# A state-space mixer: recurrence and decay factors in two halves, with the next input product between them

## The chip, the cores and the metric

The kernel runs on one core of a Trainium2 chip. The time is the device time of one launch in microseconds. Three runs of the kernel before took 2179.75 to 2182.02 us, the median is 2180.03 us.

## The reference

4 sequences of 1024 tokens, width 128, go through four layers, each with a residual and a layer norm behind it: attention with 16 heads, a gated feed-forward part, a state-space mixer, and a feed-forward part with weights rounded to -1, 0 and 1. The change lies in the mixer. Per token l, channel d (256) and state n (16) it computes

```
dt = softplus(dt_lr @ dt_proj_w.T + dt_proj_b)
A = -exp(A_log)
dA = exp(dt[l, d] * A[d, n])
dBx = dt[l, d] * x_conv[l, d] * B_ssm[l, n]
h[l] = dA[l] * h[l - 1] + dBx[l]              # h[-1] = 0
y[l, d] = sum over n of h[l, d, n] * C_ssm[l, n]  (+ x_conv * D_param)
out = (y * silu(z)) @ out_proj_w.T
```

with dt_lr, B_ssm and C_ssm projected from x_conv, and x_conv a causal convolution of the input over four tokens followed by silu.

## The kernel before

The four layers are four blocks, one after the other; `state_space` is the third. Channels lie on the 128 partitions in NB = 2 blocks (c), tokens along the free axis. A step s is one batch b, one block c and one state n, over all 1024 tokens. There are 32 steps for each batch, 128 in all. Within a batch k = 0 to 31; c changes at k = 16.

Each engine runs its own list of instructions, written out in order; semaphores join them. For a step s:
- TensorE, `spread_b(s)` (L1457): the row of B_ssm of state n is spread over the partitions into PSUM `m_pb`. It waits until the product of step s-1 has read `m_pb`.
- VectorE, `inputs(s)` (L1576): the input product `m_px = m_pb * m_dtx`. `m_px` has three buffers.
- ScalarE, `step(s)` (L1276): the decay factors, `m_pa = exp(m_dt * A)`, into PSUM. There is one `m_pa`, so it waits for the recurrence of step s-1.
- VectorE, `scan(s)` (L1586): the recurrence, one tensor_tensor_scan over 1024 tokens from `m_pa` and `m_px` into one of three buffers `m_hs`, starting from 0.
- GpSimd, `read_out(s)` (L1248): `m_hc = m_hs * m_cs`, where `m_cs` is the row of C_ssm, spread by a DMA of SyncE's queue (`readout`, L1189, four buffers).
- TensorE, `add_up(s)` (L1467): adds `m_hc` to the sum over n in PSUM `m_py`, two steps behind.

VectorE's list for step s is: `inputs(s + 1)`, work for the batch before (`behind`, L1612: k = 2, 6, 7, 8, 10), `gated(b, 0)` at k = 18, work for the batch to come (`ahead`, L1606: k = 2, 3, 17, 18), `scan(s)`.

ScalarE's list is: `step(s)`, then `ahead(b + 1, k)` (L1342): copies of the transposed tokens at k = 1 and 2, the convolution's silu for the two blocks at k = 9 and 13, copies of the projection at 16 and 17, the softplus of block 0 at 20 to 22 and of block 1 at 23 to 25 (three parts with two passes each), the gate of the two blocks at 27 and 29. The silu passes need another function table, so a table load stands before and behind them.

TensorE's list is: `spread_b(s + 2)`, `add_up(s - 2)`, `mix` of the batch before at k = 4 and 5, then `ahead(b + 1, k)` (L1479): transposes at 0 and 1, convolution of block 0 at 6 and 7, of block 1 at 10 and 11, projection at 14 and 15, widening products of dt at 19 and 21, gate products at 24 and 28. GpSimd's list is `read_out(s)`, then a power at k = 9 (for the normalisation that VectorE does at k = 10), and the softplus's rounding corrections at k = 22 to 29, one pass a step. ScalarE's softplus part 0 of block 1 (k = 23) rewrites `m_ex`, so it waits for GpSimd's first correction of block 0 (k = 22).

BANK is 512 columns, HALVES is 2, and `half_of(h)` is the slice of half h.

Of the kernel before, what the change touches and what calls it, by code (L numbers as in the profile page):

```python
# [12 lines left out]
ALU = mybir.AluOpType  # L13
ACT = mybir.ActivationFunctionType
# [6 lines left out]
BANK = 512  # L21
# [1019 lines left out]
def state_space(nc, y_d, w_proj, taps, conv, w_x, w_dt, a_log, w_out, sel, ident, z_d, following):  # L1041
# [18 lines left out]
    with ExitStack() as ctx:  # L1060
# [50 lines left out]
        def half_of(h):  # L1111
            return slice(h * BANK, (h + 1) * BANK)
# [112 lines left out]
        @block.gpsimd  # L1225
        def _(pool):
            def power(b):
                pool.wait_ge(chain, 4 * (b + 1))
                pool.tensor_tensor(rstd[:, :], ve[:, :], mhalf[:, :], ALU.pow).then_inc(pow_done, 1)

            def softplus(b, c, part):

                i = NB * b + c
                at = b % 2
                if part == 0:
                    pool.wait_ge(soft, SOFT * i + 6)
                    pool.tensor_tensor(tq[:, :], ex[:, :], tq[:, :], ALU.subtract).then_inc(round_ok, 1)
                elif part == 1:
                    pool.wait_ge(round_ok, 3 * (i - 1) + 1)
                    pool.tensor_tensor(dtx[:, at, c, :], dtx[:, at, c, :], tq[:, :], ALU.add).then_inc(round_ok, 1)  # L1240
                elif part == 2:
                    pool.wait_ge(round_ok, 3 * (i - 1) + 2)
                    pool.tensor_tensor(dt[:, at, c, :], dt[:, at, c, :], dtx[:, at, c, :], ALU.add).then_inc(round_ok, 1)
                else:
                    pool.wait_ge(round_ok, 3 * (i - 1) + 3)
                    pool.tensor_tensor(dtx[:, at, c, :], dt[:, at, c, :], xc[:, at, c, :], ALU.mult).then_inc(dtx_ok[c], 1)

            def read_out(s):  # L1248
                pool.wait_ge(scan_done, s + 1)
                pool.wait_ge(cs_in[s % CS], 16 * (s // CS + 1))  # L1250
                if s >= HC:
                    pool.wait_ge(y_acc, s - HC + 1)
                pool.tensor_tensor(hc[:, s % HC, :], hs[:, s % HS, :], cs[:, s % CS, :], ALU.mult).then_inc(hc_done, 1)  # L1253

            pool.memset(mhalf[:, :], -0.5).then_inc(mh_ok, 1)
            pool.wait_ge(mh_ok, 1)
            pool.wait_ge(sel_in, 16)
            for k in range(2):
                pool.sem_inc(held, 1)
                pool.tensor_scalar(sl[:, k * CTX:(k + 1) * CTX], sel_raw[:, k, :], 1.0, 1.0, ALU.mult, ALU.mult).then_inc(sel_ok, 1)  # L1260
            for part in range(4):
                softplus(0, 1, part)
            for b in range(BATCH):
                for k in range(STEPS):
                    read_out(STEPS * b + k)
                    if b > 0 and k == 9:
                        power(b - 1)
                    if b + 1 < BATCH and 22 <= k < 26:
                        softplus(b + 1, 0, k - 22)
                    if b + 1 < BATCH and 26 <= k < 30:  # L1270
                        softplus(b + 1, 1, k - 26)
            power(BATCH - 1)

        @block.scalar
        def _(act):
            def step(s):  # L1276
                b, c, n = s // STEPS, (s % STEPS) // NS, s % NS
                if n == 0:
                    act.wait_ge(dtx_ok[c], b + 1)
                if s:  # L1280
                    act.wait_ge(scan_done, s)
                act.activation(pa[:, :], dt[:, b % 2, c, :], ACT.Exp, scale=av[:, c * NS + n:c * NS + n + 1]).then_inc(a_done, 1)  # L1282

            def tokens_hi(b, half):
                act.wait_ge(tr_done, HALVES * b + half + 1)
# [26 lines left out]
            def softplus(b, c, part):  # L1312
# [13 lines left out]
                elif part == 1:  # L1326
                    act.wait_ge(soft, SOFT * i + 1)
                    act.activation(ex[:, :], ex[:, :], ACT.Exp, scale=-1.0).then_inc(soft, 1)
                    if b >= 2:
                        act.wait_ge(a_done, STEPS * (b - 2) + NS * (c + 1))  # L1330
                    act.wait_ge(soft, SOFT * i + 3)
                    act.activation(dt[:, at, c, :], ex[:, :], ACT.Ln, bias=1.0).then_inc(soft, 1)
                else:
# [41 lines left out]
            act.wait_ge(set_ok, 5)  # L1375
            for b in range(BATCH):
                for k in range(STEPS):
                    step(STEPS * b + k)
                    if b + 1 < BATCH:
                        ahead(b + 1, k)  # L1380

        @block.tensor
        def _(pe):
# [143 lines left out]
        def _(dve):  # L1527
# [48 lines left out]
            def inputs(s):  # L1576
# [3 lines left out]
                if s % NS == 0:  # L1580
                    dve.wait_ge(dtx_ok[c], b + 1)
                if s >= PX:
                    dve.wait_ge(scan_done, s - PX + 1)
                dve.tensor_tensor(px[:, s % PX, :], pb[:, :], dtx[:, b % 2, c, :], ALU.mult).then_inc(px_done, 1)  # L1584

            def scan(s):  # L1586
                dve.wait_ge(px_done, s + 1)
                dve.wait_ge(a_done, s + 1)
                if s >= HS:
                    dve.wait_ge(hc_done, s - HS + 1)  # L1590
                dve.tensor_tensor_scan(hs[:, s % HS, :], pa[:, :], px[:, s % PX, :], 0.0, ALU.mult, ALU.add).then_inc(scan_done, 1)  # L1591

            def softplus(b, c):

# [52 lines left out]
            for b in range(BATCH):  # L1647
                for k in range(STEPS):
                    s = STEPS * b + k
                    if s + 1 < TOTAL:  # L1650
                        inputs(s + 1)
                    if b > 0:
# [2 lines left out]
                        gated(b, 0)  # L1655
                    if b + 1 < BATCH:
                        ahead(b + 1, k)
                    scan(s)
            last = BATCH - 1
            gated(last, 1)  # L1660
            for half in range(HALVES):
# [389 lines left out]
```

## Time and profile before

| | |
|---|---|
| median of the runs | 2180.03 us |
| profiled execution | 2179.6 us |
| its span | 2177.8 us |
| granted TensorE clock, mean | 0.956 of full speed |
| TensorE busy | 1940.9 us (89%) |
| VectorE busy | 1387.3 us (64%) |
| GpSimd busy | 1290.7 us (59%) |
| ScalarE busy | 928.9 us (43%) |

The profile is of one execution. A row of a timeline has the start, the duration, the engine (PE is TensorE, PEld its weight load, DVE VectorE, ACT ScalarE, POOL GpSimd), the line of the kernel, what is written and read, a count where rows are merged, and in brackets how long the engine was idle before it and what released it. "issue" stands where the profile shows no releaser. The recurrences run from 1545.8 us to 2059.4 us of the span. An instruction's reported end can lie after the start of the next one on its engine.

### The profile page before, as it was taken

Reading aid. Unit: us, or ns where it says so; the run is one execution under the profiler, and the core shown is the slowest. Engines: PE = TensorE matmul, PEld = TensorE weight load, DVE = VectorE, ACT = ScalarE, POOL = GpSimd, SP = SyncE. Lnnn points to the kernel's source line nnn. Section 1 sums busy time; section 2 is a strip of 40 time slices with the busy share of each in tenths; the row PEclk is TensorE's granted clock in tenths of the full one; section 3 lists DMA queues with packets and bytes.
Section 4 is the critical chain, followed back from the end, with each engine's and each line's share of the span. In section 5 each row is a group of like instructions: output and inputs, shape, how many; then the busy total and the mean of one; then the engine's idle time right before and its main releaser. Section 6 shows DMA issues by size and latency. Waiting matters only on the chain. (4 is left out here: it accounts for less than half of the span.)

```text
span 2177.8 us, 32780 instructions
## 1 busy us (share of the span) xinstructions
PE 1940.9 (89%) x11122; PEld 1168.7 (54%) x11122; DVE 1387.3 (64%) x1740; ACT 928.9 (43%) x1128; POOL 1290.7 (59%) x847
## 2 busy tenths in 40 slices
PE   6999999999999999999969999995787878876747
PEld 3555555555555555555547888873443434333347
DVE  5656666666566665665624445442698889899875
ACT  2455454554544545545432222223555463552231
POOL 1777777777777777777742222220569586685552
PEclk9999999999999999999979999996699999999975
DMA  2211011010110110101111121102233433333210
GB/s 91 98 44 44 29 43 46 31 43 34 43 43 29 43 46 32 43 29 48 54 61 44 53 91 48 53 5 99 105 136 128 140 123 135 137 135 135 97 58 30
DMA packets 49427, 148.39 MB, mean 68 GB/s; under 512 B 6176, under 2 KB 7328, under 8 KB 47968
## 3 DMA queue, kind: packets, MB, share of 16 engines
q1 hardware_dynamic: 49376, 147.74, 19.3%
q8 instruction: 28, 0.46, 0.1%
q14 instruction: 23, 0.19, 0.0%
HBM read 124.39 MB, written 23.33 MB: 68 GB/s over the span
## 5 line engine op out<-in xcount | busy, mean ns | idle before, releaser
L315 POOL TENSOR_TENSOR a_acc<-a_acc,a_e 128x1024 f32<-128x1024 f32 (+3 forms) x256 | 502.8, 1964 | 88.4 <-ACT a_e L373 76.4
L373 ACT ACTIVATE a_e<-a_ps 128x1024 f32<-128x1024 f32 (+3 forms) x384 | 346.1, 918 | 338.5 <-PE a_ps L489 184.3
L1253 POOL TENSOR_TENSOR m_hc<-m_hs,m_cs 128x1024 f32<-128x1024 f32 x128 | 302.8, 2369 | 153.8 <-DVE m_hs L1591 142.7
L504 PE MATMUL a_po<-a_e,a_v 128*64 128x512 f32 (+3 forms) x1536 | 334.6, 549 | 0.7 <-ACT a_e L373 0.5
L1591 DVE TENSOR_TENSOR_SCAN m_hs<-m_pa,m_px 128x1024 f32<-128x1024 f32 x128 | 292.9, 2288 | 34.4 <-issue 21.3
L575 DVE TENSOR_REDUCE a_part<-a_ps 128x2 f32<-128x1024 f32 (+3 forms) x256 | 252.2, 1017 | 55.0 <-PE a_ps L458 54.9
L315 POOL TENSOR_TENSOR a_acc<-a_e 128x1024 f32<-128x1024 f32 x64 | 153.5, 2398 | 225.4 <-ACT a_e L373 225.4
L1282 ACT ACTIVATE m_pa<-m_dt,m_av 128x1024 f32<-128x1024 f32 x128 | 143.2, 1119 | 265.5 <-DVE m_hs L1591 265.3
L1476 PE MATMUL m_py<-m_hc,m_idf 128*128 128x512 f32 x512 | 248.8, 609 | 8.4 <-POOL m_hc L1253 8.0
L1464 PE MATMUL m_pb<-m_xs,m_sl 128*128 128x512 f32 x256 | 100.2, 474 | 101.5 <-DVE m_px L1584 100.9
L504 PEld LDWEIGHTS a_po<-a_e,a_v 128*64 128x64 f32 x1536 | 95.8, 136 | 166.9 <-issue 109.8
L483 PE MATMUL a_ps<-a_qh,a_kh 64*128 64x512 f32 (+3 forms) x768 | 168.1, 434 | 5.3 <-DVE a_xl L551 5.2
L575 DVE TENSOR_REDUCE a_nmc<-a_ps 128x2 f32<-128x1024 f32 x128 | 155.9, 1219 | 13.0 <-PE a_ps L458 12.9
L1584 DVE TENSOR_TENSOR m_px<-m_pb,m_dtx 128x1024 f32<-128x1024 f32 x128 | 153.5, 1200 | 13.1 <-PE m_pb L1464 13.1
L772 POOL TENSOR_SCALAR f_ah<-f_act 128x512 fp32r<-128x512 f32 x96 | 68.3, 712 | 146.7 <-ACT f_act L827 118.4
L1476 PEld LDWEIGHTS m_py<-m_hc,m_idf 128*128 128x128 f32 x512 | 99.0, 195 | 94.3 <-issue 69.3
L489 PE MATMUL a_ps<-a_mx,a_onr 64*128 64x512 f32 (+3 forms) x768 | 143.1, 367 | 0.0
L487 PE MATMUL a_ps<-a_qh,a_kl 64*128 64x512 f32 (+3 forms) x768 | 142.9, 367 | 0.0
L485 PE MATMUL a_ps<-a_ql,a_kh 64*128 64x512 f32 (+3 forms) x768 | 142.5, 366 | 0.0
L1464 PEld LDWEIGHTS m_pb<-m_xs,m_sl 128*128 128x128 f32 x256 | 42.5, 199 | 181.5 <-DVE m_px L1584 172.0
L458 PE MATMUL a_ps<-a_kh,a_qh 64*128 64x512 f32 (+3 forms) x768 | 137.8, 422 | 1.5 <-ACT a_qh L355 0.8
L970 DVE TENSOR_TENSOR f_al<-f_act,f_ah 128x512 fp32r<-128x512 f32 x96 | 66.2, 690 | 107.2 <-POOL f_ah L772 107.2
(198 smaller groups left out, 3554.6 us busy)
## 6 DMA issues: line engine op xcount, KB each, us to landing
m_cs<-readout_rows SPq DMA_DIRECT2D x128, 512.0 KB, 3.6
a_xb<-in_xT SPq DMA_DIRECT2D x32, 512.0 KB, 4.0
attended<-a_ots SPq DMA_DIRECT2D x64, 256.0 KB, 2.0
f_ot<-attended SPq DMA_DIRECT2D x8, 2048.0 KB, 7.9
a_w<-in_wpk SPq DMA_DIRECT2D x32, 257.0 KB, 2.7
a_e<-in_xT SPq DMA_DIRECT2D x4, 512.0 KB, 8.7
f_xt<-in_x_tok SPq DMA_DIRECT2D x8, 256.0 KB, 7.7
f_raw<-in_w_hid SPq DMA_DIRECT2D x2, 1024.0 KB, 8.6
```

The lines of the kernel that those rows point to most:

```text
L315: pool.tensor_tensor(acc[:, c, :, lo:BANK], before[:, :, lo:BANK], e[:, slot, :, lo:BANK], ALU.add).then_inc(add_done, 1)
L373: act.activation(e[:, slot, :, lo:BANK], ps[:, at, :, lo:BANK], ACT.Exp).then_inc(s_free, 1)
L483: pe.matmul(ps[:, at, h, lo:BANK], kh[rows, slot, keys], qh[rows, slot, queries], start=True, stop=False)
L487: pe.matmul(ps[:, at, h, lo:BANK], kl[rows, slot, keys], qh[rows, slot, queries], start=False, stop=False)
L489: m = pe.matmul(ps[:, at, h, lo:BANK], onr[rows, :], mx[rows, queries], start=False, stop=not diag)
L504: m = pe.matmul(po[h * DK:(h + 1) * DK, lo:BANK], v[:, slot, j, h * DK:(h + 1) * DK], e[:, exp_no(0, c, j) % ESLOTS, h, lo:BANK], start=(j ...
L575: dve.tensor_reduce(dst, pm[:, :, 0:width], AX.X, ALU.max, negate=True).then_inc(mx_free, 1)
L1253: pool.tensor_tensor(hc[:, s % HC, :], hs[:, s % HS, :], cs[:, s % CS, :], ALU.mult).then_inc(hc_done, 1)
L1282: act.activation(pa[:, :], dt[:, b % 2, c, :], ACT.Exp, scale=av[:, c * NS + n:c * NS + n + 1]).then_inc(a_done, 1)
L1476: m = pe.matmul(py[:, half_of(half)], idf[:, :], hc[:, s % HC, half_of(half)], start=False, stop=(n == NS - 1))
L1584: dve.tensor_tensor(px[:, s % PX, :], pb[:, :], dtx[:, b % 2, c, :], ALU.mult).then_inc(px_done, 1)
L1591: dve.tensor_tensor_scan(hs[:, s % HS, :], pa[:, :], px[:, s % PX, :], 0.0, ALU.mult, ALU.add).then_inc(scan_done, 1)
```

## The change

The recurrence and the decay factors are done in two halves of 512 columns. The second half of a recurrence starts from the last column of the first half. VectorE's list becomes: `scan(s, 0)`, `inputs(s + 1)`, the work for other batches, `scan(s, 1)`. ScalarE's becomes: `step(s, 0)`, `ahead(b + 1, k)`, `step(s, 1)`; a half waits for the same half of the recurrence of step s-1. The semaphores `m_scan_done` and `m_a_done` now count halves, and their waits elsewhere are adapted: `read_out`, `inputs` and the softplus wait for whole steps as before. TensorE's and SyncE's lists are untouched, and so is the order of GpSimd's.

```diff
@@ gpsimd
             def read_out(s):
-                pool.wait_ge(scan_done, s + 1)
+                pool.wait_ge(scan_done, HALVES * (s + 1))
@@ scalar
-            def step(s):
+            def step(s, half):
                 b, c, n = s // STEPS, (s % STEPS) // NS, s % NS
-                if n == 0:
+                if n == 0 and half == 0:
                     act.wait_ge(dtx_ok[c], b + 1)
                 if s:
-                    act.wait_ge(scan_done, s)
-                act.activation(pa[:, :], dt[:, b % 2, c, :], ACT.Exp, scale=av[:, c * NS + n:c * NS + n + 1]).then_inc(a_done, 1)
+                    act.wait_ge(scan_done, HALVES * (s - 1) + half + 1)
+                act.activation(pa[:, half_of(half)], dt[:, b % 2, c, half_of(half)], ACT.Exp,
+                               scale=av[:, c * NS + n:c * NS + n + 1]).then_inc(a_done, 1)
...
                 for k in range(STEPS):
-                    step(STEPS * b + k)
+                    step(STEPS * b + k, 0)
                     if b + 1 < BATCH:
                         ahead(b + 1, k)
+                    step(STEPS * b + k, 1)
@@ vector
                 if s >= PX:
-                    dve.wait_ge(scan_done, s - PX + 1)
+                    dve.wait_ge(scan_done, HALVES * (s - PX + 1))
                 dve.tensor_tensor(px[:, s % PX, :], pb[:, :], dtx[:, b % 2, c, :], ALU.mult).then_inc(px_done, 1)
 
-            def scan(s):
-                dve.wait_ge(px_done, s + 1)
-                dve.wait_ge(a_done, s + 1)
-                if s >= HS:
-                    dve.wait_ge(hc_done, s - HS + 1)
-                dve.tensor_tensor_scan(hs[:, s % HS, :], pa[:, :], px[:, s % PX, :], 0.0, ALU.mult, ALU.add).then_inc(scan_done, 1)
+            def scan(s, half):
+                cols = half_of(half)
+                dve.wait_ge(a_done, HALVES * s + half + 1)
+                if half == 0:
+                    dve.wait_ge(px_done, s + 1)
+                    if s >= HS:
+                        dve.wait_ge(hc_done, s - HS + 1)
+                    carried = 0.0
+                else:
+                    dve.wait_ge(scan_done, HALVES * s + 1)
+                    carried = hs[:, s % HS, BANK - 1:BANK]
+                dve.tensor_tensor_scan(hs[:, s % HS, cols], pa[:, cols], px[:, s % PX, cols], carried, ALU.mult,
+                                       ALU.add).then_inc(scan_done, 1)
@@
                     s = STEPS * b + k
+                    scan(s, 0)
                     if s + 1 < TOTAL:
                         inputs(s + 1)
...
                     if b + 1 < BATCH:
                         ahead(b + 1, k)
-                    scan(s)
+                    scan(s, 1)
```

## Rows read from the trace of the kernel before

**Rows 1.** Busy time of each engine in the mixer's second batch (PE, PEld, DVE, ACT, POOL).

```profile
1671.00:1806.00 135.00, 107.28 (x319) 54.63 (x319) 121.56 (x98) 66.02 (x62) 97.50 (x43) 0.99 0.38 133
```

**Rows 2.** Waits of VectorE, 1542 to 2062 us: total, times, longest.

```profile
DVE m_hs L1591 <- issue: 21.3, 11, 3.4
DVE m_px L1584 <- PE m_pb L1464: 13.1, 5, 8.7
DVE m_y L1573 <- POOL m_rstd L1229: 8.9, 3, 3.0
```

**Rows 3.** Timeline of VectorE over a plain step.

```profile
1563.38 1.20 DVE L1584 TENSOR_TENSOR m_px<-m_pb,m_dtx 128x1024 f32<-128x1024 f32 x1
1564.71 2.29 DVE L1591 TENSOR_TENSOR_SCAN m_hs<-m_pa,m_px 128x1024 f32<-128x1024 f32 x1
1566.91 1.20 DVE L1584 TENSOR_TENSOR m_px<-m_pb,m_dtx 128x1024 f32<-128x1024 f32 x1
```

**Rows 4.** Timeline of VectorE where other work stands ahead of the recurrence.

```profile
1552.69 0.68 DVE L1531 TENSOR_TENSOR m_xl<-m_pr,m_xh 128x512 fp32r<-128x512 f32 x1
1553.28 2.28 DVE L1591 TENSOR_TENSOR_SCAN m_hs<-m_pa,m_px 128x1024 f32<-128x1024 f32 x1
```

**Rows 5.** VectorE without and with a column operand: duration in ns, min/median/max.

```profile
L970 DVE TENSOR_TENSOR f_al<-f_act,f_ah x96: 676/692/695, 1142.8 to 1467.1; 128x512 fp32r<-128x512 f32 x96
L979 DVE SCALAR_TENSOR_TENSOR f_act<-f_pu,f_sc,f_gate x32: 740/746/752, 1140.8 to 1435.4; 128x512 f32<-128x512 f32 x32
```

**Rows 6.** ScalarE's groups by shape, 1543 to 2062 us: busy us, mean ns.

```profile
L1340 ACT ACTIVATE m_tq<-m_tq 128x1024 f32<-128x1024 f32 x6 | 6.3, 1057 | 0.2
L1307 ACT ACTIVATE m_xs<-m_pr 64x512 fp32r<-64x512 f32 x6 | 3.5, 583 | 0.1
```

**Rows 7.** Timeline of TensorE, spread products around the convolution of steps 6 and 7.

```profile
1568.17 0.73 PE L1464 MATMUL m_pb<-m_xs,m_sl 128*128 128x512 f32 x2 [1.07 <-DVE m_px L1584]
...
1578.22 0.63 PE L1464 MATMUL m_pb<-m_xs,m_sl 128*128 128x512 f32 x2
```

**Rows 8.** Timelines of VectorE and TensorE, steps 19 and 20, first batch.

```profile
1617.91 1.20 DVE L1584 TENSOR_TENSOR m_px<-m_pb,m_dtx 128x1024 f32<-128x1024 f32 x1
1622.15 0.40 PE L1441 MATMUL m_pr<-m_xs,m_wdl 128*128 128x512 f32 x1
```

**Rows 9.** Timelines of GpSimd, ScalarE and VectorE, steps 22 to 24, first batch.

```profile
1632.20 2.36 POOL L1253 TENSOR_TENSOR m_hc<-m_hs,m_cs 128x1024 f32<-128x1024 f32 x1 [1.14 <-PE m_py L1476]
1636.97 1.11 ACT L1322 ACTIVATE m_ex<-m_pr,m_cv 128x1024 f32<-128x1024 f32 x1 [3.69 <-POOL m_tq L1237]
1638.98 1.12 ACT L1282 ACTIVATE m_pa<-m_dt,m_av 128x1024 f32<-128x1024 f32 x1
1640.18 2.29 DVE L1591 TENSOR_TENSOR_SCAN m_hs<-m_pa,m_px 128x1024 f32<-128x1024 f32 x1 [3.41 <-issue]
```

**Rows 10.** Timelines of VectorE, TensorE and ScalarE, steps 28 and 29, first batch.

```profile
1652.98 1.20 DVE L1584 TENSOR_TENSOR m_px<-m_pb,m_dtx 128x1024 f32<-128x1024 f32 x1
1655.55 2.29 DVE L1591 TENSOR_TENSOR_SCAN m_hs<-m_pa,m_px 128x1024 f32<-128x1024 f32 x1 [1.36 <-issue]
1657.70 0.40 PE L1422 MATMUL m_pr<-m_xh,m_wzl 128*128 128x512 f32 x1
1659.01 1.28 ACT L1301 ACT_TABLE_LOAD   x1
1660.30 1.02 ACT L1301 ACTIVATE m_sz<-m_pr 128x1024 f32<-128x1024 f32 x1
```

**Rows 11.** Timeline of TensorE, start of the second batch.

```profile
1672.77 1.98 PE L1476 MATMUL m_py<-m_hc,m_idf 128*128 128x512 f32 x4 [1.20 <-POOL m_hc L1253]
1674.59 0.60 PE L1390 MATMUL m_pr<-m_idf,m_xt 128*128 128x128 f32 x4
```

**Rows 12.** Timeline of VectorE, the last recurrence.

```profile
2057.11 2.29 DVE L1591 TENSOR_TENSOR_SCAN m_hs<-m_pa,m_px 128x1024 f32<-128x1024 f32 x1 [1.24 <-ACT m_pa L1282]
```

**Rows 13.** Timeline of TensorE behind the longest wait of VectorE.

```profile
1643.64 1.22 PE L1464 MATMUL m_pb<-m_xs,m_sl 128*128 128x512 f32 x2 [2.83 <-DVE m_px L1584]
```

More of the change, by code:

```diff
@@ L1329, in softplus @@
                     if b >= 2:
-                        act.wait_ge(a_done, STEPS * (b - 2) + NS * (c + 1))
+                        act.wait_ge(a_done, HALVES * (STEPS * (b - 2) + NS * (c + 1)))
                     act.wait_ge(soft, SOFT * i + 3)
```

## The prediction

> **What bounds the kernel now.** I read the page first: its busy shares put TensorE highest (89%), but that is a mean over attention, two feed-forward parts and the mixer, and only the mixer is edited. The busy times by stage came next, to see which engine fills the mixer; then VectorE's waits there; then the timelines of VectorE, ScalarE, GpSimd and TensorE side by side.
>
> In the mixer's second batch (135 us) VectorE is busy for 121.56 us and TensorE for 107.28, the others far less [rows 1]. VectorE runs all 128 steps in one queue, so the mixer lasts as long as that queue. Its idle time is small [rows 2]: 21.3 us in 11 waits marked "issue", ahead of the recurrence; 13.1 us for TensorE's product, of which the 8.7 us of the start stay as they are; and three waits of 3.0 us for GpSimd's power. The 11 are 3.41, 1.36 and 1.36 us in each of the first three batches (18.4 us), and 1.46 and 1.45 us in the second and third. At each of them ScalarE's decay factors end 0.1 us before the recurrence starts (1638.98 + 1.12 against 1640.18 [rows 9]): they are ScalarE's lateness.
>
> The whole batch is 133 us, 32 steps. A plain step takes 3.53 us: the input product starts at 1563.38, the recurrence at 1564.71, the next product at 1566.91 [rows 3]. So the recurrence holds VectorE for 2.20 us and the product for 1.33. Where another instruction stands behind the product, that one starts 1.12 us after it: the 0.21 us between is the price of a recurrence that waits for the product just ahead of it. A 512-column instruction holds VectorE for 0.59 us [rows 4], against the 1.12 for 1024 columns: 0.53 of data and 0.06 fixed.
>
> **The change, part by part.**
>
> *Plain steps.* Half a recurrence is (2.20 - 0.06) / 2 + 0.06 = 1.13 us. The second half takes its start value from a column; a VectorE instruction with such an operand lasts 746 ns where one without lasts 692 [rows 5], so I take 1.19. No instruction now waits for its direct predecessor, so the product is 1.12. The step is 1.13 + 1.12 + 1.19 = 3.44 us, 0.09 less. The bounds: 0.15 less if the column is free, and 0.04 more if each half carries a whole instruction's duration beyond its data (about 0.13 us by the 1200 ns product). In a step that has other VectorE work behind the product the 0.21 us was hidden already, so it gains nothing and pays 0.12. Of the 128 steps 26 are such (4, 8, 8 and 6 by batch). Of the 102 plain ones nine are left out for now. 93 x -0.09 = -8.4 us; 26 x 0.12 = +3.1 us.
>
> The Trainium skill (VectorE: DVE Perf Modes, the section on the TRN2 errata) gives an fp32 tensor_tensor (N + 151) / 0.96 ns and calls the fixed part a cost that small tiles pay per tile. The durations here agree (692 ns for 512 columns), the distances between starts don't (0.59 us). By the rule, 128 added instructions cost 0.157 us each, 20 us in place of the 8 us that 0.06 each make; the fourth rival below works the same thing out from rows.
>
> *Waits of VectorE that shrink.* The normalisation of the batch before (step 10) waits 3.0 us for a power that GpSimd starts behind the readout of step 9. The first half of step 10 now runs in that wait: 3 x -1.13 = -3.4 us. The last recurrence waits 1.24 us for its factors, with nothing to run meanwhile [rows 12]; its first half now has its factors early: -1.1 us beyond the plain gain. At the start, the first half needs no second product: -0.4 us.
>
> *TensorE-bound steps.* In the first batch the convolution makes two pairs of steps TensorE-bound (6 and 7, 10 and 11): from one spread product to that of two steps later it needs 10.05 us [rows 7], which the change leaves. So steps 6 to 14 gain nothing. In steps 9 and 13 ScalarE gates the convolution; its second half of factors is queued behind that, which I work out as 0.25 us a time: +0.5 us.
>
> *ScalarE's queue, the part that decides.* Every step's ScalarE order is now: first half, the next batch's job for this step, second half. I count from the start of the first half of the recurrence of the step before: without a wait that step's halves start at 0 and 2.25, its product at 1.13, and this step's first half at 3.44. This step's first half of factors may start at 1.26 (1.21 for the recurrence's half, 0.05 to be seen) and clears ScalarE by 1.86. Half of a factor instruction is 1.12 - (1.06 - 0.58) = 0.64 us [rows 6, 9], 0.70 with its semaphore. VectorE wants the second half at 3.44 + 2.25 = 5.69, so the job must be over by 4.99. Before, the factors were done ahead of the job and a whole recurrence and a product lay between it and the next need. And a job's TensorE and GpSimd inputs hang on the previous step's product or readout, which have not moved ahead as ScalarE has. What waits behind the job: the second half, hence VectorE, hence everything.
> - Step 20 (softplus of block 0): TensorE ends the widening product 3.44 us after the previous step's input product ended (1617.91 + 1.20 to 1622.55) [rows 8]. That end is now at 2.33, so the job starts at 5.8, takes 2.0 for two passes and the second half is ready at 8.5: VectorE waits 2.8 us where it waited for nothing. +2.8.
> - Step 23 (softplus of block 1): it waits until GpSimd has done the readout of step 22 and one subtraction. From readout to the job's start is 4.77 us (1632.20 to 1636.97) [rows 9]. So the second half is ready 0.07 + 4.77 + 2.01 + 0.70 = 7.55 after the end of step 22, and VectorE wants it at 2.2: 5.3 us for 3.41. +1.9.
> - Step 27 (gate of block 0): table, pass and table are 1.29 + 1.04 + 1.30 = 3.63 us [rows 10]; 1.86 + 3.63 + 0.70 = 6.2, a wait of 0.5 for 1.36. -0.9.
> - Step 29 (gate of block 1): its product leaves TensorE 3.92 us after the previous step's input product (1652.98 + 1.20 to 1658.10) [rows 10], now 6.25. Pass, table and half add 1.04 + 1.30 + 0.70: ready at 9.3, a wait of 3.6 for 1.36. +2.2.
> - Steps 21, 22, 24, 25 (two passes, 2.1 us), 16 and 17 (two copies, 1.2 us) fit. Step 13 in batches 2 and 3: 1.55 for 1.46, +0.1.
> - Step 1 of batches 2 and 3: it copies transposes that end 2.42 us after the start of the product ahead of them [rows 11], which itself waits for GpSimd. With TensorE undelayed the wait is 1.0; GpSimd, now a softplus job later relative to VectorE, makes it 1.5. +1.5.
>
> Steps 20 to 29 make +6.0 us for each of three batches, 18.0; step 1 twice, +3.0; step 13, +0.2: together +21.2 us.
>
> GpSimd's own queue holds: readout and softplus alternate at 2.32 us apart through steps 22 to 29 and stay just ahead of the recurrence's need (about 1 us at step 31), helped by the longer waits. No DMA is moved; a readout row is fetched once per whole step as before.
>
> *Sum.* -8.4 + 3.1 - 3.4 - 1.1 - 0.4 + 0.5 + 21.2 = +11.5 us. The profiled execution took 2179.6 us, 0.4 under the median of the runs, so the forecast is 2191 us.
>
> **The rivals.** What a measurement can tell from no change is 0.2%, 4.4 us.
> 1. *The halves are cheap.* If the column costs nothing, the step saves 0.15 and all of the sum falls by 128 x 0.06 = 7.7 us: 2183.5, no change that can be told. For it: nothing here shows a recurrence with a column. Against: the 54 ns of [rows 5].
> 2. *Faster.* ScalarE reaches its job half a step earlier and the softplus and gate inputs are in time after all, because TensorE serves them sooner than the 3.44 and 3.92 us. Then only the gains stand: with the costs of the column about -10 us, 2170. It decides from the point where the four waits grow by less than 3.2 us a batch in place of 6.0. Against it: the inputs hang on the product of VectorE's own queue.
> 3. *Longer waits.* TensorE stands idle through each long wait and its clock may drop: after the 3.41 us wait, with TensorE idle for 2.83, the next spread product took 1.22 us [rows 13] where others take 0.73. If that hits the widening and the transposes, about 1 us more at steps 1 and 29: 2195, inside the forecast's own range.
> 4. *Dear halves.* With 0.13 fixed in place of 0.06, 128 x 0.07 = 9 us more: 2200.
>
> That the change does not do what it says: the first half of the next recurrence could in principle wait for the readout's buffer; three buffers leave a whole step, so no.
>
> **How the numbers follow.** Forecast with the third, 2186 to 2197: 0.64. Dear halves: 0.11. Cheap halves, within 0.2%: 0.14. Faster: 0.11. So slower by over 0.2% has 0.75, within it 0.14, faster 0.11. The range for 8 in 10 takes in the cheap halves and the dear ones: 2182 to 2201.
>
> **What would show it.** Plain steps 3.44 us apart between like halves; half recurrences starting 1.13 and 1.19 us before what follows; VectorE idle ahead of the second half at steps 20 (2.8), 23 (5.3), 29 (3.6) and 27 (0.5), all released by ScalarE; the wait for the power at 1.8; a mixer longer by about 11 us and nothing moved outside it. The forecast is wrong if step 20 shows no wait, or if a plain step is not under 3.53 us.

## The result and the profile after

The changed kernel took 2205.6 us (median of 5 runs, 2204.5 to 2207.4) against 2180.75 us for the kernel before (5 runs), a ratio of 1.0116 with a 95% interval of 1.0102 to 1.013. It is slower by 25 us. The forecast was 2191, with a range of 2182 to 2201: the sign was right, and less than half of the loss was foreseen.

The profiled execution of the kernel after took 2207.4 us, its span is 2205.6, so from profile to profile 27.8 us came in. From the first product's start to the last recurrence's end, the mixer took 543.9 us for 517.2: 26.7 us more. The other 1.1 us lie outside: the first product starts 0.84 us later, but the last VectorE instruction of the layer before it was already 0.89 us later (1482.21 for 1481.32).

The busy groups of the page (line, engine, operation, count, busy us, mean ns, idle before and its releaser):

```profile
L1282 ACT ACTIVATE m_pa<-m_dt,m_av 128x512 f32<-128x512 f32 x256 | 173.2, 687 | 193.7 <-DVE m_hs L1599 193.5
L1599 DVE TENSOR_TENSOR_SCAN m_hs<-m_pa,m_hs,m_px 128x512 f32<-128x512 f32 x128 | 163.1, 1275 | 50.9 <-ACT m_pa L1282 50.6
L1599 DVE TENSOR_TENSOR_SCAN m_hs<-m_pa,m_px 128x512 f32<-128x512 f32 x128 | 153.1, 1196 | 1.0 <-ACT m_pa L1282 1.0
```

Every second half (the one that reads a column of `m_hs`) lasts 79 ns more than a first half, and nearly all idle time of the recurrence, 50.9 us, stands ahead of second halves. The waits of VectorE in the mixer, 1542 to 2090 us, answer to [rows 2]:

```profile
DVE m_hs L1599 <- ACT m_pa L1282: 51.6, 24, 5.4
DVE m_px L1586 <- PE m_pb L1466: 19.1, 11, 8.7
DVE m_y L1575 <- POOL m_rstd L1229: 5.5, 3, 1.9
```

Waits for ScalarE went from 21.3 to 51.6 us and those for TensorE's spread product from 13.1 to 19.1; only the wait for the power shrank, by the 3.4 us that were forecast. A plain step, VectorE's timeline, against [rows 3]:

```profile
2025.05 1.20 DVE L1599 TENSOR_TENSOR_SCAN m_hs<-m_pa,m_px 128x512 f32<-128x512 f32 x1
2026.16 1.20 DVE L1586 TENSOR_TENSOR m_px<-m_pb,m_dtx 128x1024 f32<-128x1024 f32 x1
2027.28 1.27 DVE L1599 TENSOR_TENSOR_SCAN m_hs<-m_pa,m_hs,m_px 128x512 f32<-128x512 f32 x1
2028.47 1.20 DVE L1599 TENSOR_TENSOR_SCAN m_hs<-m_pa,m_px 128x512 f32<-128x512 f32 x1
```

1.11 + 1.12 + 1.19 = 3.42 us, from first half to first half, where it was 3.53. So the plain step got what it was meant to get. The waits of the first batch's timeline, of which the later batches repeat most (ends in brackets: idle us and releaser):

```profile
1580.20 1.23 DVE L1586 TENSOR_TENSOR m_px<-m_pb,m_dtx 128x1024 f32<-128x1024 f32 x1 [1.45 <-PE m_pb L1466]
1582.88 1.28 DVE L1599 TENSOR_TENSOR_SCAN m_hs<-m_pa,m_hs,m_px 128x512 f32<-128x512 f32 x1 [1.46 <-ACT m_pa L1282]
1593.77 1.23 DVE L1586 TENSOR_TENSOR m_px<-m_pb,m_dtx 128x1024 f32<-128x1024 f32 x1 [1.65 <-PE m_pb L1466]
...
1601.43 1.28 DVE L1599 TENSOR_TENSOR_SCAN m_hs<-m_pa,m_hs,m_px 128x512 f32<-128x512 f32 x1 [1.46 <-ACT m_pa L1282]
...
1631.32 1.28 DVE L1599 TENSOR_TENSOR_SCAN m_hs<-m_pa,m_hs,m_px 128x512 f32<-128x512 f32 x1 [2.78 <-ACT m_pa L1282]
1641.65 1.23 DVE L1586 TENSOR_TENSOR m_px<-m_pb,m_dtx 128x1024 f32<-128x1024 f32 x1 [1.10 <-PE m_pb L1466]
1647.21 1.28 DVE L1599 TENSOR_TENSOR_SCAN m_hs<-m_pa,m_hs,m_px 128x512 f32<-128x512 f32 x1 [4.33 <-ACT m_pa L1282]
1656.03 1.28 DVE L1599 TENSOR_TENSOR_SCAN m_hs<-m_pa,m_hs,m_px 128x512 f32<-128x512 f32 x1 [1.89 <-ACT m_pa L1282]
1663.53 1.28 DVE L1599 TENSOR_TENSOR_SCAN m_hs<-m_pa,m_hs,m_px 128x512 f32<-128x512 f32 x1 [0.57 <-ACT m_pa L1282]
1674.06 1.28 DVE L1599 TENSOR_TENSOR_SCAN m_hs<-m_pa,m_hs,m_px 128x512 f32<-128x512 f32 x1 [3.59 <-ACT m_pa L1282]
```

These are steps 9 (a product and a second half), 12, 13, 20, 23 (a product and a second half), 25, 27 and 29. Steps 20 (2.78), 23 (1.10 + 4.33 = 5.43), 27 (0.57) and 29 (3.59) stand as forecast (2.8, 5.3, 0.5, 3.6). Steps 9, 13 and 25 don't: they are the new waits that the sum lacks.

Where the 26.7 us lie is best read from the starts of the 128 input products, each stretch of them after minus before (us). Three of the experiments of the next section stand beside it ("best" is the last version with halves):

| products (batch: stretch) | after | job last | jobs one step late | best |
|---|---|---|---|---|
| 1: 0 to 2, the start | +0.9 | +0.9 | +0.9 | +0.9 |
| 1: 10 to 17, both convolutions | +4.4 | +0.5 | -0.3 | -0.3 |
| 1: 21 to 32, softplus and gate | +7.9 | +5.2 | +2.1 | -5.7 |
| 2: 34 to 44, other batches' work | -0.1 | -1.6 | -0.5 | -1.5 |
| 2: 48 to 51, projection | +1.8 | +0.1 | -0.2 | -0.2 |
| 2: 53 to 64, softplus and gate | +8.7 | +5.1 | +2.1 | -5.4 |
| 4: 96 to 127, no job left | -3.9 | -3.9 | -2.9 | -3.9 |

The fourth batch has the halves and none of ScalarE's jobs: there the change gains. In every batch with jobs it loses.

### The profile page after: what moved, and what is told of

Read it like the earlier page. It is cut to its first block and busy times, and to the rows that moved or that the text cites. A ratio compares the mean times of both kernels' runs of the same rounds, so it can differ in the third digit from the quotient of the medians.

```text
span 2205.6 us, 33164 instructions
## 1 busy us (share of the span) xinstructions
PE 1957.4 (89%) x11122; PEld 1181.1 (54%) x11122; DVE 1393.8 (63%) x1868; ACT 957.4 (43%) x1256; POOL 1289.7 (58%) x847
## 5 line engine op out<-in xcount | busy, mean ns | idle before, releaser
L1478 PE MATMUL m_py<-m_hc,m_idf 128*128 128x512 f32 x512 | 262.6, 639 | 1.7 <-POOL m_hc L1253 1.7
L1282 ACT ACTIVATE m_pa<-m_dt,m_av 128x512 f32<-128x512 f32 x256 | 173.2, 687 | 193.7 <-DVE m_hs L1599 193.5
L1599 DVE TENSOR_TENSOR_SCAN m_hs<-m_pa,m_hs,m_px 128x512 f32<-128x512 f32 x128 | 163.1, 1275 | 50.9 <-ACT m_pa L1282 50.6
L1586 DVE TENSOR_TENSOR m_px<-m_pb,m_dtx 128x1024 f32<-128x1024 f32 x128 | 153.7, 1200 | 19.3 <-PE m_pb L1466 19.1
L1599 DVE TENSOR_TENSOR_SCAN m_hs<-m_pa,m_px 128x512 f32<-128x512 f32 x128 | 153.1, 1196 | 1.0 <-ACT m_pa L1282 1.0
L1478 PEld LDWEIGHTS m_py<-m_hc,m_idf 128*128 128x128 f32 x512 | 104.6, 205 | 90.6 <-issue 75.5
```

The lines of the kernel that those rows point to most:

```text
L1282: act.activation(pa[:, half_of(half)], dt[:, b % 2, c, half_of(half)], ACT.Exp, scale=av[:, c * NS + n:c * NS + n + 1]).then_inc(a_done, 1)
L1478: m = pe.matmul(py[:, half_of(half)], idf[:, :], hc[:, s % HC, half_of(half)], start=False, stop=(n == NS - 1))
L1599: dve.tensor_tensor_scan(hs[:, s % HS, cols], pa[:, cols], px[:, s % PX, cols], carried, ALU.mult, ALU.add).then_inc(scan_done, 1)
```

## The experiments

Theory A, taken from the prediction: the halves themselves gain, and the loss comes from ScalarE's second half of factors, which is queued behind a job whose inputs (from TensorE or GpSimd) come late. Theory B: the halves, doubled in number, and steps bound by TensorE with its lower clock are the cost, not ScalarE's order. A further rival: GpSimd's full queue holds VectorE, and ScalarE only shows it. Each run's ratio is against the kernel before in the same round. The time ahead of the mixer moves from profile to profile: its first product starts between 1537.8 and 1543.0 us, 1.5 and 2.7 us earlier in two runs that differ from the changed kernel only behind that point. So where a few us matter, the length of the mixer in the profile stands beside the time.

**ScalarE's halves alone.** The kernel before with the factors in two halves around the job; VectorE's recurrence whole.

```diff
-            def step(s):
+            def step(s, half):
...
-                act.activation(pa[:, :], dt[:, b % 2, c, :], ACT.Exp, ...)
+                act.activation(pa[:, half_of(half)], dt[:, b % 2, c, half_of(half)], ACT.Exp, ...)
...
-                    step(STEPS * b + k)
+                    step(STEPS * b + k, 0)
                     if b + 1 < BATCH:
                         ahead(b + 1, k)
+                    step(STEPS * b + k, 1)
...
-                dve.wait_ge(a_done, s + 1)
+                dve.wait_ge(a_done, HALVES * (s + 1))
```

> The kernel before with only ScalarE's part of the change: factors in two halves with the job for the next batch between them; the recurrence stays whole and nothing moves on VectorE. Theory A (the loss of the change is ScalarE's second half queued behind the job): a whole recurrence needs the second half 1.25 us after the one before ends, so every job of more than some 0.0 us shows. Per batch with a job: step 20 +2.4, step 23 +2.9, steps 27 and 29 +2.3 each, steps 9 and 13 +6 together, two-pass steps 21, 22, 24, 25 +2.2 each, steps 16 and 17 +1.25 each, steps 1 and 2 +0.65 each: about 28 us, three times, so about 2265 us. Theory B (the loss is in the halves of the recurrence and in TensorE's clock, not in ScalarE's order): the factors are hidden behind the product, 2181 us.

2284.0 us, ratio 1.0469 (1.0451 to 1.0487): 104 us slower, even more than A's 85. VectorE's waits in it:

```profile
DVE m_hs L1593 <- issue: 106.8, 31, 6.5
```

31 waits ahead of the recurrence in place of 11: most steps with a job now wait for the job. B, which expected nothing here, falls as a full account.

**The job behind both halves.** The changed kernel, with ScalarE's order first half, second half, job.

```diff
                     step(STEPS * b + k, 0)
+                    step(STEPS * b + k, 1)
                     if b + 1 < BATCH:
                         ahead(b + 1, k)
-                    step(STEPS * b + k, 1)
```

> The changed kernel with one move undone: ScalarE does both halves of the factors and then the job. Theory A: the job now delays the first half of the next step instead, which VectorE wants 1.2 us later than it wanted the second half, while the job starts up to 2.3 us later. Waits of VectorE: step 20 1.7 (2.8 in the changed kernel), 23 4.2 (5.4), 29 2.4 (3.6), but 27 1.7 (0.6): about 5 us less per batch, 2190 us. Theory B: no change, 2205 us.

2185.4 us, ratio 1.0024 (1.0014 to 1.0034): 20 us of the 25 are back by moving one line. The step's own wait at 20 falls to 1.6 and at 23 to 4.1, those at 27 and 29 grow to 1.7 and 4.1 (the table loads now stand ahead of the first half; 29 was expected at 2.4). The convolution's stretch falls from +4.4 to +0.5, and the wait at step 25 is gone. A did not name these two, nor that only 7 waits for TensorE are left of 11 (13.6 us of 19.1).

**Two scratch buffers.** The changed kernel with `m_ex` doubled and a second `m_tq` laid over an idle tile, so that the softplus of block 1 does not wait for GpSimd's correction of block 0.

```diff
-        ex = sb("m_ex", [P, CTX], F32)
+        ex = sb("m_ex", [P, 2, CTX], F32)
+        tqs = (tq[:, :], r[:, :, :].rearrange("p t d -> p (t d)"))
...
-                    if i > 1:
-                        act.wait_ge(round_ok, 3 * (i - 2) + 1)
+                    if i > 2:
+                        act.wait_ge(round_ok, 3 * (i - 3) + 1)
```

> The changed kernel with two buffers for the softplus's two scratch tiles, so that block 1 on ScalarE no longer waits for GpSimd's corrections of block 0. Theory A: the waits of steps 22 to 25 (5.4 and 1.9 us a batch) go, the others stay: -22 us, 2184 us. Rival: GpSimd's queue of readouts and corrections, which starts no earlier, becomes what the recurrence waits for, and only half comes back: 2194 us. Theory B: the waits go but TensorE-bound steps keep the time, 2200 us.

2194.4 us, ratio 1.0063 (1.0047 to 1.008), 11 us under the changed kernel; A asked for 22, the rival for 11. Yet no wait of VectorE for GpSimd's `m_hc` appears, so the rival's number came out without its mechanism. The wait at 23 went from 4.33 to 1.06 and that at 25 to nothing, but step 20 now shows 3.61, step 1 shows 1.25. VectorE's waits behind the start:

```profile
DVE m_hs L1600 <- ACT m_pa L1283: 35.6, 19, 3.6
DVE m_px L1587 <- PE m_pb L1467: 15.7, 16, 1.8
```

The start's own wait, 7.1 us where it was 8.7, lies ahead of this window. Behind the start the changed kernel waited 10.4 us for TensorE in 10 places. So ScalarE gave up 16.0 us, and TensorE took 5.3 of them back: -10.7, against the 10.2 us by which the mixer is shorter (533.7 for 543.9).

**Halves back to back.** The kernel before; only the recurrence is cut, with no product between its halves.

```diff
-                dve.tensor_tensor_scan(hs[:, s % HS, :], pa[:, :], px[:, s % PX, :], 0.0, ...)
+                for half in range(HALVES):
+                    cols = half_of(half)
+                    if half:
+                        dve.wait_ge(scan_done, HALVES * s + 1)
+                    carried = hs[:, s % HS, BANK - 1:BANK] if half else 0.0
+                    dve.tensor_tensor_scan(hs[:, s % HS, cols], pa[:, cols], px[:, s % PX, cols], carried, ...)
```

> The kernel before with the recurrence in two halves back to back, nothing moved, factors whole. It prices the halves alone. With 0.06 us fixed, 0.06 for the column operand and 0.21 for the wait on the first half: 0.33 us a step, +42 us, 2222 us. If back-to-back halves need no such gap: 0.12 a step, 2196 us. If halves were free: 2181 us.

2207.0 us, ratio 1.0127 (1.0111 to 1.0144): between the two expectations. VectorE's timeline of a plain step:

```profile
1562.73 1.20 DVE L1584 TENSOR_TENSOR m_px<-m_pb,m_dtx 128x1024 f32<-128x1024 f32 x1
1564.06 1.22 DVE L1596 TENSOR_TENSOR_SCAN m_hs<-m_pa,m_px 128x512 f32<-128x512 f32 x1
1565.32 1.28 DVE L1596 TENSOR_TENSOR_SCAN m_hs<-m_pa,m_hs,m_px 128x512 f32<-128x512 f32 x1
1566.52 1.20 DVE L1584 TENSOR_TENSOR m_px<-m_pb,m_dtx 128x1024 f32<-128x1024 f32 x1
```

1.33 + 1.26 + 1.20 = 3.79 us. A first half with the product behind it holds VectorE for 1.11; with its dependent half behind it, 1.26 (0.15 for the wait on the direct predecessor, not the 0.21 that a product costs). So the product between the halves is worth 3.79 - 3.42 = 0.37 us a step: without it the halves lose.

**Two scratch buffers, whole recurrences.** The kernel before with the buffers of the third experiment alone.

> The kernel before, whole recurrences, with two buffers for the softplus's two scratch tiles. It takes out the 3.41 us wait for GpSimd in three batches and should leave the 1.36, 1.36 and 1.46 us of table loads: -10 us, 2170 us. Theory A and its rivals agree here; the run is the partner of the next one.

2179.5 us, ratio 0.9996 (0.9987 to 1.0006): nothing, where 10 us were expected. Its waits of VectorE:

```profile
DVE m_px L1585 <- PE m_pb L1465: 19.2, 10, 6.8
DVE m_y L1574 <- POOL m_rstd L1230: 8.9, 3, 3.0
DVE m_hs L1592 <- issue: 8.2, 6, 1.4
```

The three waits of 3.41 are gone ("issue" 21.3 to 8.2), and TensorE's product has 10 waits in place of 5: without the start's, 12.4 us for 4.4. Three waits for GpSimd's `m_hc` (2.1 us) are new as well. It looks as if GpSimd stood behind the products: with readouts and corrections alternating through steps 22 to 29 it takes 2.32 us for each of 16 passes, and the wait of 3.41 had been its slack. The run with spread corrections below tests this.

**Jobs and corrections one step later, with one and with two buffers.** Both start from the changed kernel: ScalarE's `ahead(b + 1, k - 1)` at step k, GpSimd's corrections at 23 to 30 for 22 to 29.

```diff
-                    if b + 1 < BATCH and 22 <= k < 26:
-                        softplus(b + 1, 0, k - 22)
+                    if b + 1 < BATCH and 23 <= k < 27:
+                        softplus(b + 1, 0, k - 23)
...
-                    if b + 1 < BATCH:
-                        ahead(b + 1, k)
+                    if b + 1 < BATCH and k:
+                        ahead(b + 1, k - 1)
```

One buffer:

> The changed kernel with ScalarE's jobs (and GpSimd's corrections) one step later, one buffer as before. Theory A: step 20's and 29's lateness goes, the two waits for GpSimd (5.4 and 1.9 us a batch) stay, since GpSimd moved with ScalarE: 2154 + 22 = 2176 us. Theory B: 2195 us.

Two buffers:

> The changed kernel with two buffers for the softplus's scratch tiles and every ScalarE job one step later (GpSimd's corrections too), so that each job's TensorE input is ready when it starts. Theory A (only readiness and the 3.1 us window count): left are 0.5 us at the four jobs with table loads, 1.9 us for the power and the TensorE-bound steps of the first batch: some 17 us less in each of three batches, 2154 us, faster than the kernel before and than that one with two buffers. Theory B (TensorE-bound steps and its dropping clock hold the time): TensorE's waits stay, 2175 us or more.

2174.1 us (0.9978, 0.9968 to 0.9989) with one and 2162.6 us (0.992, 0.9903 to 0.9936) with two. The first is as expected, the second 9 us above. The halves are unchanged; only a job's inputs are now there when ScalarE comes to it. That turns +25 into about -5 us with one buffer (the mixer takes 514.6 us for 517.2), and it is the sharpest evidence for A: the halves are as many as before and the loss is gone. With two buffers this is what is left ahead of VectorE, behind the start:

```profile
DVE m_hs L1600 <- POOL m_hc L1254: 11.4, 12, 1.1
DVE m_px L1587 <- PE m_pb L1467: 7.0, 8, 1.7
DVE m_hs L1600 <- ACT m_pa L1283: 4.7, 9, 1.2
```

ScalarE has fallen from 51.6 to 4.7 us, and the bound is GpSimd's queue, 12 waits for its readout.

**Corrections spread out.** On top of the run before, block 0 corrected at steps 23, 25, 27, 29, block 1 at 28 and 31 and at 1 and 3 of the next batch; and the same idea on the kernel before with two buffers (22, 24, 26, 28; 27, 30; 1, 3); and the first of these with the job behind both halves.

```diff
-                    if b + 1 < BATCH and 23 <= k < 27:
-                        softplus(b + 1, 0, k - 23)
-                    if b + 1 < BATCH and 27 <= k < 31:
-                        softplus(b + 1, 1, k - 27)
+                    if b + 1 < BATCH and k in (23, 25, 27, 29):
+                        softplus(b + 1, 0, (k - 23) // 2)
+                    if b + 1 < BATCH and k in (28, 31):
+                        softplus(b + 1, 1, (k - 28) // 3)
+                    if b > 0 and k in (1, 3):
+                        softplus(b, 1, (k + 3) // 2)
```

> The changed kernel with two scratch buffers and the ScalarE and GpSimd parts of the softplus one step later (the run before of that kind took 2162.6 us and had twelve waits of VectorE for GpSimd's correction product m_hc, 11.4 us in all, each of 0.5 to 1.1), and now GpSimd's softplus corrections spread out over more steps, block 0 on steps 23, 25, 27, 29, block 1 on 28, 31 and on 1 and 3 of the next batch, instead of in two heaps. Theory A (the waits for m_hc come only from GpSimd's queue being full on steps 22 to 33): they go, 2162.6 - 11.4 = 2151. Rival B (what GpSimd gives, TensorE with its clock takes: the next spread product is late at the same steps): within 3 us of 2162.6.

2155.3 us (0.9886, 0.9869 to 0.9902): the waits for `m_hc` are gone, and 7 of the 11 us came. In place of the other 4 there is a wait of its own making, 5.1 us in three places:

```profile
1657.43 2.35 POOL L1247 TENSOR_TENSOR m_dtx<-m_dt,m_xc 128x1024 f32<-128x1024 f32 x1
1659.73 2.37 POOL L1254 TENSOR_TENSOR m_hc<-m_hs,m_cs 128x1024 f32<-128x1024 f32 x1
1659.81 0.69 ACT L1285 ACTIVATE m_pa<-m_dt,m_av 128x512 f32<-128x512 f32 x1 [2.03 <-POOL m_dtx L1247]
1659.87 1.23 DVE L1589 TENSOR_TENSOR m_px<-m_pb,m_dtx 128x1024 f32<-128x1024 f32 x1 [1.70 <-issue]
```

In the timeline of all engines, GpSimd's last correction of block 0 ends at 1659.78, and the next batch's first product, which reads `m_dtx`, starts 0.09 later.

> The kernel before (whole recurrences, whole factors) with two scratch buffers and the same spreading of GpSimd's softplus corrections (steps 22, 24, 26, 28 and 27, 30, then 1 and 3 of the next batch). With two buffers alone the three waits of 3.41 went and yet the time stayed at 2179.5, because GpSimd's queue took back 10 us. Theory A: with the queue relieved the 10 us come, 2169 to 2170. Rival B (another bound behind, TensorE's product): 2179. Beside the run with halves and the same relief (A expects 2151) it tells what the halves are worth where no queue stands in their way: 18 us by A; and 8.4 us if only the plain steps' 0.09 a step is gained.

2167.5 us (0.9942, 0.9925 to 0.9958): with the queue relieved the kernel with whole recurrences gains the 12 us that two buffers alone did not bring (10.6 of them in the mixer, 506.8 for 517.4). So it was GpSimd's queue that took them back there, and neither buffers nor order is worth much alone.

> The run with spread corrections, and ScalarE's job of each step behind both factor halves instead of between them. Theory A (a table load now costs the next step's first half what it cost the whole factor before, 1.6 us where it is 0.5 with the job in between, four such jobs a batch): 2151 + 3 x 4 x 1.1 = 2164. Rival B (with its inputs ready a step early the job hides as well behind both halves): within 3 us of the run with the job between.

2159.2 us (0.9911, 0.9894 to 0.9927), 4 us above the run with the job between, with intervals that overlap, and 5.7 us longer in the mixer (501.6 for 495.9). A priced the difference at 13, B at 3 at most: it lies between, nearer to B. With its inputs ready, a job costs little in either place. Behind the first recurrence the waits for ScalarE are 17.2 us in 10 places against 3.9 in 7, all of them 1.7 to 1.8 us ahead of a first half behind a table load. Against these 13.3 us more, the 5.1 us for `m_dtx` are not there and the waits for TensorE's product fell from 5.2 to 2.1: 13.3 - 5.1 - 3.1 = 5.1 of the 5.7 us.

**The best version, and its partner.** Block 0 corrected at 23, 24, 26, 27, block 1 at 29, 31, 1, 3; and exactly this schedule with whole recurrences and factors.

```diff
-                    if b + 1 < BATCH and k in (23, 25, 27, 29):
-                        softplus(b + 1, 0, (k - 23) // 2)
-                    if b + 1 < BATCH and k in (28, 31):
-                        softplus(b + 1, 1, (k - 28) // 3)
+                    if b + 1 < BATCH and k in (23, 24, 26, 27):
+                        softplus(b + 1, 0, (23, 24, 26, 27).index(k))
+                    if b + 1 < BATCH and k in (29, 31):
+                        softplus(b + 1, 1, (k - 29) // 2)
```

> The run with late jobs, two buffers and spread corrections took 2155.25 us, and one wait was made by its own spreading: the product of the next batch's first step waits 1.70 us, three times (5.1 us), for GpSimd's last correction of block 0 (1657.43 + 2.35, product at 1659.87). Here the block-0 corrections stand at steps 23, 24, 26, 27 and those of block 1 at 29, 31 and 1, 3 of the next batch. Theory A: the 5.1 us go, 2150. Rival B: GpSimd's queue is full again at 23 to 27 and its readouts give the 5 us back, 2155.

> Exactly the schedule of the run beside it (two buffers, ScalarE's jobs one step later, GpSimd's corrections at 23, 24, 26, 27, 29, 31, 1, 3), but with whole recurrences and whole factors in the old order: the pair tells what the halves alone are worth where no job holds back a second half. Theory A (the prediction's gain terms hold without its wait terms: -8.4 + 3.1 - 3.4 - 1.1 - 0.4 = -10.2, and the table loads of the two gate steps and of the convolution hide better behind half a step, 0.8 us each, some 8 times: another -6): the halves are worth 16, so 2166 here against 2150. Rival B (only the plain steps gain): 8, so 2158.

2149.9 us (0.9867, 0.985 to 0.9883), the fastest of all, with the 5 us gone as A said. Behind the start, VectorE waits for ScalarE 4.2 us and for TensorE 5.6 in the whole mixer. Its partner took 2178.0 us (0.999, 0.998 to 1.0), 12 above A's expectation and 20 above B's: the late jobs suit the halves and harm the whole factors, whose mixer takes 518.8 us for 506.8 with the jobs in their old steps. Its waits:

```profile
DVE m_hs L1594 <- issue: 14.0, 10, 1.5
DVE m_px L1587 <- PE m_pb L1467: 6.5, 7, 1.5
DVE m_xs L1539 <- ACT m_crow L1313: 4.5, 6, 1.3
DVE m_xl L1534 <- ACT m_xh L1289: 2.3, 4, 0.6
```

Six waits for `m_crow` and four for `m_xh` are VectorE's own work that reads a copy which ScalarE now makes a step later; in the version with halves that work stands behind the next input product and ahead of a second half, and shows no such wait. So a fair price of the halves is against the fastest whole version that was run, 2167.5 us: they are worth some 18 us there (2167.5 - 2149.9), 15.8 of them in the mixer (506.8 for 491.0). The two differ in their schedule too, and a better one for whole recurrences is not ruled out.

## Why the prediction was wrong in size and right in sign

*Right.* The plain step (3.44 foretold, 3.42 measured). The mechanism, ScalarE's second half behind a job, which the first two experiments and the late jobs show. The waits at steps 20, 23, 27 and 29 in the first batch, each within 0.15 us; the wait for the power, 1.85 for 1.8. The waits at steps 20 and 29 refute the second rival (faster), and the 79 ns of the column the first (a free one). That the product between the halves is what pays is shown by the cut without it, which loses 27 us.

*Wrong: "Steps 21, 22, 24, 25 ... fit".* Step 25 waits 1.9 us in each of three batches, 5.7 us. ScalarE's third part of block 1 rewrites `m_tq`, so it needs GpSimd's second correction, as its first part needs the first. The timeline of ScalarE and GpSimd after:

```profile
1648.57 2.36 POOL L1253 TENSOR_TENSOR m_hc<-m_hs,m_cs 128x1024 f32<-128x1024 f32 x1 [4.19 <-DVE m_hs L1599]
1650.88 2.36 POOL L1240 TENSOR_TENSOR m_dtx<-m_dtx,m_tq 128x1024 f32<-128x1024 f32 x1
1653.27 1.06 ACT L1339 ACTIVATE m_tq<-m_ex 128x1024 f32<-128x1024 f32 x1 [2.23 <-POOL m_dtx L1240]
1654.36 1.06 ACT L1341 ACTIVATE m_tq<-m_tq 128x1024 f32<-128x1024 f32 x1
1655.33 1.28 ACT L1282 ACTIVATE m_pa<-m_dt,m_av 128x512 f32<-128x512 f32 x2
```

It was there to be worked out by the prediction's own formula for step 23: readout to job 4.77, two passes 2.01, half 0.70, together 7.5 us after the end of step 23's recurrence, which VectorE asks for 3.42 + 2.2 = 5.6 us after it: 1.9. That step was judged by its passes' length and not by its inputs. With two buffers the wait is gone.

*Wrong: the convolution's steps, "which I work out as 0.25 us a time".* Products 10 to 17 of the first batch took 4.4 us more where the sum has some 0.3 (0.5, less two plain steps). In step 9 the silu starts at 1579.73, when the last convolution matmul has ended (1579.30 + 0.39). Silu, table load and half take 1.11 + 1.28 + 0.69 = 3.1 us to 1582.8, while VectorE wants the half 1.12 + 0.1 us after its product of 1580.20: a wait of 1.46, six times what was put down. And since TensorE is the bound from there to step 14, each such wait delays its next spread product as well. TensorE then comes back at half its clock:

```profile
1586.45 1.22 PE L1466 MATMUL m_pb<-m_xs,m_sl 128*128 128x512 f32 x2 [2.39 <-DVE m_px L1586]
1587.47 3.01 PE L1478 MATMUL m_py<-m_hc,m_idf 128*128 128x512 f32 x4
```

The granted clock is 0.50 from 1586.45 to 1588.45. From this spread product to the next one, with a convolution between them, it is 6.65 us (to 1593.10) where it was 5.08 before (1583.48 to 1588.56, behind an idle of 0.73 us). So 1.6 of the 4.4 us are the clock's. With the job last this stretch falls to +0.5, with late jobs to -0.3: it is the job's place that made it.

*Wrong: "steps 16 and 17 ... fit", and rival 3's size.* In batches 2 and 3 the products issued in steps 16 and 17 wait 1.00 and 0.69 us for TensorE, 3.4 us together. Here too the clock comes in. The kernel after by stretches (start:end, length, busy us of PE, PEld, DVE, ACT, POOL, then the granted clock, DMA share, GB/s):

```profile
1743.40:1745.60 2.20, 0.00 (x0) 0.00 (x0) 2.20 (x3) 1.38 (x2) 2.14 (x1) 1.00 0.10 39
1745.60:1747.60 2.00, 1.93 (x5) 1.08 (x6) 2.00 (x3) 0.69 (x1) 0.93 (x2) 0.79 0.32 121
1747.60:1749.60 2.00, 2.00 (x4) 0.49 (x3) 2.00 (x3) 0.69 (x1) 1.63 (x1) 0.50 0.38 141
1749.60:1752.00 2.40, 2.40 (x6) 0.66 (x5) 1.74 (x2) 0.32 (x1) 1.70 (x1) 0.88 0.62 210
```

and the same place with the job last:

```profile
1733.70:1736.00 2.30, 0.00 (x0) 0.00 (x0) 2.29 (x3) 1.28 (x2) 0.84 (x1) 1.00 0.24 61
1736.00:1738.00 2.00, 1.89 (x6) 1.05 (x6) 2.00 (x3) 0.69 (x1) 0.68 (x1) 1.00 0.65 234
1738.00:1740.00 2.00, 2.00 (x6) 0.47 (x4) 2.00 (x3) 0.69 (x1) 1.68 (x1) 1.00 0.00 0
```

In both, TensorE stands idle in the wait of step 13 (2.39 and 2.55 us). In the kernel after it comes back at half clock, 1.2 of 2.4 GHz: the four matmuls of the sum over n take 3.12 us where others take 1.88, the projection 2.34 where it takes 1.93, and products 48 to 51 cost 1.8 us more. With the job last the clock stays full, and they cost 0.1. The third rival named this, with about 1 us more each time at steps 1 and 29, 4 us in all. It came elsewhere. Step 20 of batches 2 and 3 waits 3.65 us where it waits 2.78 in the first: in step 18 TensorE stands idle for 1.68 and 0.40 us in all three, and behind it the four matmuls of the skip term take 1.98 us in the first batch (1620.91, granted clock 1.00) and 3.26 in the second (1763.25, 0.64). From the spread product behind the 1.68 us to the end of the widening matmuls it is 8.77 us in the first batch and 9.63 in the second; the wait grew by 0.87 us. So the clock's part is 1.6 us in the convolution, 3.5 at the projection and 1.7 at step 20: some 6.8 of the 15.2 us that the sum lacked, each behind an idle of TensorE. In step 23 the product waits 1.10 us behind widening matmuls of 0.63 us in place of 0.40; that part adds nothing, as the second half of step 23 would have waited for it anyway (5.43 in all). Over the mixer the granted clock fell from 0.96 to 0.91.

*Wrong in size, the other way.* Step 1 waits 0.77 us, not 1.5; the plain steps give 0.11, not 0.09, and the last batch with the last recurrence gains 2.4 us more than foretold (6.2 from its first product to the end of its last recurrence, where the terms make 3.85).

*The start.* It was to gain 0.4 and lost 0.9, in the two products behind the first. The product of step 1 now stands behind step 0's first half, which waits 0.98 us for its factors; before, it stood ahead of the recurrence.

Set against the 15.2 us that the sum lacked in the mixer (26.7 in place of 11.5): step 25 5.7, convolution 4.1, projection 3.5, step 20 of batches 2 and 3 1.7, start 1.3, step 9 of batches 2 and 3 1.1 (the second half waits 0.55 us behind the silu and its table load, where the sum had nothing), less some 2 for step 1 and its neighbours and 2.4 for the last batch. That is 13.0; where the other 2 us lie is open.

*Dear halves.* The plain step alone, 3.42, refutes the fourth rival. A page had spoken for it: by the Trainium skill (VectorE: DVE Perf Modes, the section on the TRN2 errata) 128 more instructions cost 0.157 us each, an estimate from its formula of (N + 151) / 0.96 ns. Here they don't: a first half holds VectorE for 1.11 us and a whole recurrence for 2.20, so that a cut without wait and column costs 0.02. From a product to a recurrence that waits for it are 1.33 us, to one that doesn't 1.12. The Trainium skill (the same page, the section on the DRAIN you can't avoid) says of a chain of copies that the semaphores between them cost nothing extra; a wait on the direct predecessor does in this trace, 0.21 us here and 0.15 between the two halves of the run with halves back to back.

## What to carry to other kernels

When a queue gets an instruction behind a job that it used to precede, work out for every single job when its inputs arrive, measured from a common event, before looking at how long the job takes: step 25, judged by its length alone, was 1.9 us late three times, for a reason that had been priced two steps earlier. A wait can cost more than its own length: where TensorE stood idle in it and came back at half clock, that added some 6.8 us here. Cutting the critical instruction so that something independent fits between the pieces pays (0.37 us a step against the cut alone), but not where a half stands behind a job whose inputs are late: the same edit was +25 us as made, about -5 with the jobs one step later, and with two scratch buffers and spread corrections as well it was worth some 18 us against the fastest version with whole recurrences. And a wait that an engine off the path used as its slack (GpSimd's 3.41) can't be removed by itself: two buffers gave nothing until the corrections were spread.

## What the runs showed of the hardware that was not expected

- An idle of the same length left TensorE's clock once at half and once full (2.39 and 2.55 us above; after 2.39 us at 1604.99 the spread product took 0.72, after 2.39 us at 1586.45 it took 1.22; after 1.68 and 0.40 us in step 18 the clock was 1.00 in the first batch and 0.64 in the second). The length of the last idle time alone doesn't decide it; what does was not found here.
- A wait on the direct predecessor costs VectorE 0.21 us behind a product of 1024 columns and 0.15 behind a half recurrence.
- The start column costs a recurrence 79 ns in its duration and 0.08 us in the distance to the next instruction (1.19 for 1.11).
- Half a factor instruction lasts 687 ns, two of them back to back 1.28 to 1.30 us where the whole takes 1.12: the cut costs ScalarE 0.16 to 0.18 us where they follow each other.
